# Second norm and RMS sum of squares: work moved from VectorE and TensorE to ScalarE and GpSimd, shared weights split 512 columns at a time

**Profile.** One profiled execution on the slowest core, in us unless ns is written; L12 is line 12 of the kernel. 1 busy time (PEld: TensorE's weight loads), 2 busy tenths in 40 slices (PEclk: granted clock), 3 DMA queues, 4 the chain that ended last, 5 costly groups with the idle time before them and its releaser, 6 DMA issues.

```text
span 373.8 us, 12932 instructions
## 1 busy us (share of the span) xinstructions
PE 362.9 (97%) x4978; PEld 315.0 (84%) x4983; DVE 280.2 (75%) x561; ACT 218.6 (58%) x453; POOL 200.8 (54%) x193
## 2 busy tenths in 40 slices
PE   8989998999999989999999999999999999999996
PEld 4546555778888769899999999999999999999995
DVE  7996388999899985579976987777777675555543
ACT  5688667677677755648276746555555634333222
POOL 2000003978778785311364687868767787674240
PEclk9999999999999999999999999999999999999999
DMA  8956031000197007999425465574685865665443
GB/s 265 375 63 60 2 134 37 2 4 30 32 353 184 31 31 265 330 336 271 88 92 108 104 110 104 95 118 88 104 109 91 100 101 103 100 114 77 70 58 113
DMA packets 53043, 45.35 MB, mean 121 GB/s; under 512 B 31524, under 2 KB 46996, under 8 KB 52856
## 3 DMA queue, kind: packets, MB, share of 16 engines
q1 hardware_dynamic: 43048, 32.09, 32.5%
q0 software_dynamic: 7488, 10.27, 18.2%
q10 hardware_dynamic: 2448, 2.18, 1.8%
HBM read 27.60 MB, written 10.49 MB: 102 GB/s over the span
## 4 chain that ended last, share of the span: by engine, by line
PE 72%; POOL 13%; DVE 7%; issue 5%; ACT 3%; ACTq 0%; POOLq 0%; DVEq 0%
PE ps L1630 37%; PE ps L1648 18%; PE ps L1413 7%; POOL tmp L554 3%; POOL tmp L558 2%; POOL tmp L575 2%; PE ps L1399 2%; POOL h2s L579 2%; POOL tmp L573 2%; POOL wx L563 2%; PE ps L1341 2%; DVE st L937 1%; PE ps L1533 1%; PE ps L1361 1%; DVE tmp L1254 1%
## 5 line engine op out<-in xcount | busy, mean ns | idle before, releaser
L1630 PE MATMUL ps<-tmp,wx 128*128 128x128 bf16 x1776 | 105.5, 219 | 0.0
L1630 PEld LDWEIGHTS ps<-tmp,wx 128*128 (+1 forms) x1776 | 102.3, 98 | 0.9 <-issue 0.2
L611 POOL DMA_INDIRECT out<-tmp,dk x39 | 72.0, 1846 | 38.0 <-SPq L515 32.5
L857 ACT ACTIVATE tmp<-tmp 128x512 bf16<-128x512 f32 x55 | 34.6, 629 | 80.8 <-PE ps L1648 61.6
L1648 PE MATMUL ps<-wx,tmp 128*128 (+1 forms) x660 | 80.7, 273 | 0.2 <-DVE tmp L1260 0.2
L1648 PEld LDWEIGHTS ps<-wx,tmp 128*128 128x128 bf16 x660 | 62.2, 98 | 6.9 <-DVE tmp L1260 0.5
L1254 DVE TENSOR_TENSOR tmp<-ps,tmp 128x512 f32<-128x512 f32 x55 | 37.9, 689 | 37.7 <-PE ps L1630 32.1
L1630 PE MATMUL ps<-w_hl,wx 128*128 128x128 bf16 x864 | 51.3, 219 | 0.9 <-ACT tmp L846 0.9
L606 POOL DMA_INDIRECT tmp<-h2rows,src_i x39 | 42.1, 1081 | 16.7 <-issue 10.8
L1630 PEld LDWEIGHTS ps<-w_hl,wx 128*128 (+1 forms) x864 | 49.6, 98 | 1.4 <-issue 1.0
L1260 DVE TENSOR_TENSOR tmp<-tmp 128x512 bf16<-128x512 f32 x55 | 38.3, 696 | 10.1 <-ACT tmp L857 9.9
(11 more groups left out here) (194 smaller groups left out, 555.2 us busy)
## 6 DMA issues: line engine op xcount, KB each, us to landing
wx<-in_wexp SPq DMA_DIRECT2D x26, 512.0 KB, 5.4
xres<-in_x SPq DMA_DIRECT2D x4, 512.0 KB, 6.6
h2rows<-h2s ACTq DMA_DIRECT2D x16, 128.0 KB, 3.4
out<-h2s SPq DMA_DIRECT2D x12, 128.0 KB, 2.1
h2s<-in_wmod SPq DMA_DIRECT2D x1, 1024.0 KB, 9.5
wx<-decay_rows SPq DMA_DIRECT2D x16, 64.0 KB
modr<-mod_rows SPq DMA_DIRECT2D x1, 1024.0 KB, 4.4
wx<-in_wqkvu SPq DMA_DIRECT2D x1, 768.0 KB, 6.8
```

The source lines that it names most:

```text
L611: e.indirect_dma_start(t["out"], bass.IndirectOffsetOnAxis(ap=dst_i[:, j:j + 1], axis=0), yb[(NA + j) % 2], None, compute_op=ALU.add).then ...
L857: e.activation(hs[p][:, 0:FF], hf[p], ACT.Copy).then_inc(s["inner_high"], 1)
L1630: ins = e.matmul(half(bank, m * P), weight(at_, weights(part, w) + k * FF + m * P, P), xT[f % NXT][:, (2 * a + k) * P:(2 * a + k + 1) * P] ...
```

**Starting point.**

- median of 3 runs: 378.85 us (378.01 to 379.61)
- the profiled execution's own time: 375.64 us
- its span: 373.8 us
- granted TensorE clock: 1.0 of full speed
- TensorE products busy: 362.9 us, 97%
- TensorE weight loads busy: 315.0 us, 84%
- VectorE busy: 280.2 us, 75%
- ScalarE busy: 218.6 us, 58%
- VectorE busy between 110 and 120 us of the span: 9.72 of 10 us
- GpSimd busy: 200.8 us, 54%

**Task.**

```python
def _layernorm(x, axis=-1, eps=1e-05):
    m = jnp.mean(x, axis=axis, keepdims=True)
    v = jnp.var(x, axis=axis, keepdims=True)
    return (x - m) / jnp.sqrt(v + eps)
...
h = _layernorm(x) * (1 + ca) + sa
# attention: blocks of 32, 16 heads of 16, decayed state kv
    o = o * jax.lax.rsqrt(jnp.mean(o * o, axis=-1, keepdims=True) + EPS)
    o = u * o
    return o @ W_out.T
x = x + ga * attention(h)
h = _layernorm(x) * (1 + cb) + sb
# feed-forward: a shared gated MLP, and 8 experts, top 2 per token
    out = out + silu(h @ gate[e].T) * (h @ up[e].T) @ down[e].T * comb[:, e]
x = x + gb * (out + shared)
```

**Change tried.** GpSimd adds the squares of the two feature blocks of a tile, and TensorE multiplies the sum by the matrix of ones once, where it multiplied both blocks. In the second norm ScalarE makes the negative of the root, VectorE takes the reciprocal of both in one operation, and ScalarE makes the shift (mean times the negative inverse), which VectorE made before. For the last tile VectorE makes the normalised rows, and ScalarE runs a silu of one column in its place. The shared expert's weights are split in eight parts of 512 columns, in steps 2, 3 and 9 to 14, where there were four of 1024 in steps 2, 9, 11 and 13.

```diff
--- before.py
+++ after.py
@@ -40,7 +40,7 @@
 
 BY_PE = (3, 4, 5, 6, 7, NA)
 
-PARTS_AT, SCALED_AT = (2, 9, 11, 13), (0, 1, 2, 3)
+PARTS_AT, SCALED_AT = (2, 3, 9, 10, 11, 12, 13, 14), (0, 1, 2, 3)
 COPIES = NH + 7
 PASSES = ((0, 0), (0, 1), (1, 0))
 
@@ -112,7 +112,7 @@
         st2 = sb("st2", [P, 2, 6])
         mv2 = sb("mv2", [P, 2, 2])
 
-        rs2 = sb("rs2", [P, 2, 6])
+        rs2 = sb("rs2", [P, 2, 8])
         logit = sb("logit", [P, NT, NE])
 
         early_rows = h2s[:].rearrange("p t d -> p (t d)").bitcast(f32)
@@ -251,8 +251,8 @@
                  "ln1_stats ln1_moments ln1_root ln1_inverse ln1_shift ln1_rows ln1_turned inputs_high part_low "
                  "projected u_taken v_taken qk_whole qk_high qkvu_high qkvu_low "
                  "q_masked q_summed q_decayed k_turned k_decayed scores weighted values_added "
-                 "kv_product state_made state_masked state_decayed squares y_gated "
-                 "out_product rms_root rms_inverse x1_made ln2_stats ln2_moments ln2_root ln2_inverse "
+                 "kv_product state_made state_masked state_decayed squares squares_summed y_gated "
+                 "out_product rms_root rms_inverse x1_made ln2_stats ln2_moments ln2_root ln2_negative ln2_inverse "
                  "ln2_shift ln2_rows h2_scaled h2_made h2_high h2_low h2_turned h2_taken logit_product "
                  "logits_taken counts_loaded expert_high expert_low "
                  "shared_loaded down_loaded shared_high shared_low routing routing_exp ranks rows_found "
@@ -356,16 +356,20 @@
 
 
 
-        def shared_part(whole_, at_):
-            return whole_, wx[:, at_[0]:at_[0] + PIECE], wx[:, at_[1]:at_[1] + PIECE]
-
-        def both_halves(c):
-            return early_rows.rearrange("p (b c d) -> p b c d", b=B, d=D)[:, :, c:c + 2].rearrange("p b c d -> p b (c d)")
-
-        SHARED_PARTS = [shared_part(both_halves(NC - 4), [SHARED_AT + weights(2, a) for a in range(2)]),
-                        shared_part(both_halves(NC - 2), [SECOND_DOWN + a * PIECE for a in range(2)]),
-                        shared_part(early_stage[:, 0:PIECE], [SHARED_AT + weights(0, a) for a in range(2)]),
-                        shared_part(early_stage[:, PIECE:2 * PIECE], [SHARED_AT + weights(1, a) for a in range(2)])]
+
+        def shared_halves(whole_, at_):
+            return [(whole_[h], *(wx[:, at_[a] + h * PIECE // 2:at_[a] + (h + 1) * PIECE // 2] for a in range(2))) for h in range(2)]
+
+        def down_halves(c):
+            return [early_rows[:, (c + NC * b) * D:(c + 2 + NC * b) * D] for b in range(B)]
+
+        def stage_halves(q):
+            return [early_stage[:, q * PIECE + h * PIECE // 2:q * PIECE + (h + 1) * PIECE // 2] for h in range(2)]
+
+        SHARED_PARTS = [*shared_halves(down_halves(NC - 4), [SHARED_AT + weights(2, a) for a in range(2)]),
+                        *shared_halves(down_halves(NC - 2), [SECOND_DOWN + a * PIECE for a in range(2)]),
+                        *shared_halves(stage_halves(0), [SHARED_AT + weights(0, a) for a in range(2)]),
+                        *shared_halves(stage_halves(1), [SHARED_AT + weights(1, a) for a in range(2)])]
         SHARED_PARTS_AT = PARTS_AT
 
 
@@ -577,6 +581,9 @@
                     tile = tile_of(h)[0]
                     wait(e, "h2_high", h + 1)
                     e.tensor_tensor(h2s[:, tile, D:2 * D], h2[:, h % 2], h2s[:, tile, 0:D], ALU.subtract).then_inc(s["h2_low"], 1)
+                if mine(n - 1):
+                    wait(e, "squares", n)
+                    e.tensor_tensor(sq[:, (n - 1) % 2, 0], sq[:, (n - 1) % 2, 0], sq[:, (n - 1) % 2, 1], ALU.add).then_inc(s["squares_summed"], 1)
 
             def scale_down(b, part):
 
@@ -744,15 +751,17 @@
                 if mine(m):
                     wait(e, "ln2_moments", m + 1)
                     e.activation(rs2[:, m % 2, 2:3], mv2[:, m % 2, 1:2], ACT.Sqrt, bias=epst[:, 0:1]).then_inc(s["ln2_root"], 1)
+                    e.wait_ge(s["ln2_root"], m + 1)
+                    e.activation(rs2[:, m % 2, 3:4], rs2[:, m % 2, 2:3], ACT.Copy, scale=-1.0).then_inc(s["ln2_negative"], 1)
                 if mine(h):
                     wait(e, "h2_made", h + 1)
                     if h == 0:
                         e.wait_ge(s["woutg_made"], B)
 
                     if h == NT - 8:
-                        e.wait_ge(s["shared_low"], 1)
+                        e.wait_ge(s["shared_low"], 2)
                     if h == NT - 4:
-                        e.wait_ge(s["shared_low"], 2)
+                        e.wait_ge(s["shared_low"], 4)
                     e.activation(h2s[:, tile_of(h)[0], 0:D], h2[:, h % 2], ACT.Copy).then_inc(s["h2_high"], 1)
                 if mine(v):
                     wait(e, "values_added", v + 1)
@@ -768,24 +777,27 @@
 
                     wait(e, "out_product", m + 2)
                     e.activation(rs2[:, (m + 1) % 2, 0:1], half(OUT_BANK, D, 1), ACT.Sqrt, scale=1.0 / D, bias=epst[:, 1:2]).then_inc(s["rms_root"], 1)
-                if mine(m):
-                    wait(e, "ln2_shift", m + 1)
+                if m == NT - 1:
+
+                    e.activation(silu_back[:], epst[:, 0:1], ACT.Silu)
+                elif mine(m):
+                    wait(e, "ln2_inverse", m + 1)
+                    e.activation(rs2[:, m % 2, 6:7], mv2[:, m % 2, 0:1], ACT.Copy, scale=rs2[:, m % 2, 5:6]).then_inc(s["ln2_shift"], 1)
+                    e.wait_ge(s["ln2_shift"], m + 1)
                     wait(e, "h2_made", m - 1)
                     e.activation(xn2[:, m % 2], xres[:, tile_of(m)[0]], ACT.Identity,
-                                 scale=rs2[:, m % 2, 3:4], bias=rs2[:, m % 2, 4:5]).then_inc(s["ln2_rows"], 1)
+                                 scale=rs2[:, m % 2, 4:5], bias=rs2[:, m % 2, 6:7]).then_inc(s["ln2_rows"], 1)
                 if n in SHARED_PARTS_AT:
                     whole_, high, _ = SHARED_PARTS[SHARED_PARTS_AT.index(n)]
-                    if n == SHARED_PARTS_AT[0]:
+                    if n in SHARED_PARTS_AT[0:2]:
                         e.wait_ge(s["shared_scaled"], 2)
-                    elif n == SHARED_PARTS_AT[1]:
+                    elif n in SHARED_PARTS_AT[2:4]:
 
                         e.wait_ge(s["second_scaled"], 2)
                         e.wait_ge(s["values_added"], NT // 2)
                         e.wait_ge(s["kv_product"], NT // 2)
                     else:
                         e.wait_ge(s["shared_loaded"], 16 * 2)
-                    if n < SHARED_PARTS_AT[2]:
-                        high, whole_ = (a_.rearrange("p (b n) -> p b n", b=B) if len(a_.shape) == 2 else a_ for a_ in (high, whole_))
                     e.activation(high, whole_, ACT.Copy).then_inc(s["shared_high"], 1)
                 if mine(l):
                     tile = tile_of(l)[0]
@@ -1111,16 +1123,16 @@
                     queries_keys_low(3, (3,))
                 if mine(m):
                     wait(e, "ln2_root", m + 1)
-                    e.reciprocal(rs2[:, q, 3:4], rs2[:, q, 2:3]).then_inc(s["ln2_inverse"], 1)
-                    wait(e, "ln2_inverse", m + 1)
-                    e.scalar_tensor_tensor(out=rs2[:, q, 4:5], in0=mv2[:, q, 0:1], scalar=-1.0, in1=rs2[:, q, 3:4],
-                                           op0=ALU.mult, op1=ALU.mult).then_inc(s["ln2_shift"], 1)
+                    wait(e, "ln2_negative", m + 1)
+                    e.reciprocal(rs2[:, q, 4:6], rs2[:, q, 2:4]).then_inc(s["ln2_inverse"], 1)
+                if m == NT - 1:
+                    e.wait_ge(s["ln2_inverse"], NT)
+                    e.wait_ge(s["h2_made"], m - 1)
+                    e.tensor_scalar(xn2[:, q], xres[:, tile], mv2[:, q, 0:1], rs2[:, q, 4:5], ALU.subtract, ALU.mult).then_inc(s["ln2_rows"], 1)
                 if n - 1 in SHARED_PARTS_AT:
                     x = SHARED_PARTS_AT.index(n - 1)
                     whole_, high, low = SHARED_PARTS[x]
                     e.wait_ge(s["shared_high"], x + 1)
-                    if x < 2:
-                        low, high = (a_.rearrange("p (b n) -> p b n", b=B) for a_ in (low, high))
                     e.tensor_tensor(low, whole_, high, ALU.subtract).then_inc(s["shared_low"], 1)
 
             count = [0]
@@ -1523,12 +1535,11 @@
                 b = r % B
                 if r == 0:
                     e.wait_ge(s["woutg_made"], B)
-                wait(e, "squares", r + 1)
+                wait(e, "squares_summed", r + 1)
                 wait(e, "y_gated", r + 1)
                 wait(e, "x1_made", r)
                 wait(e, "rms_root", r)
-                for k in range(KD):
-                    e.matmul(half(OUT_BANK, D), sq[:, r % 2, k], ones[:], start=k == 0, stop=k == KD - 1)
+                e.matmul(half(OUT_BANK, D), sq[:, r % 2, 0], ones[:], start=True, stop=True)
                 for k in range(KD):
                     ins = e.matmul(half(OUT_BANK, 0, D), yfeat[:, r % 2, k], woutg[:, b, k, :], start=k == 0, stop=k == KD - 1)
```

**Forecast.** The prediction took VectorE to bound the attention steps. Its terms, -1.9 + 0.3 - 0.5 - 0.6 = -2.7 us, were cut by 0.5 for ScalarE's longer path and GpSimd's tight steps to -2.2: 376.7 us, range 374.7 to 379.5.

**Effect.** The edit saved 0.55% of the run time.

The changed kernel takes 376.81 us (median of 20 runs, 374.41 to 380.63); the kernel before took 378.81 us in as many (376.88 to 380.65). The ratio is 0.9945, with a 95% interval of 0.9923 to 0.9966: faster by 2.0 us, and by 1.3 us at the near end of the interval. The medians are of all runs; the ratio leaves out the two of the kernel after that lie over 1.5% above its fastest.

What follows compares the result with a forecast made beforehand.

Steps and rivals of the forecast that it cites:

- VectorE sets the step: Attention stage: VectorE, busy 9.72 of 10 us between 110 and 120 us, was said to bound each step of 5.21 us.
- the split would cost 0.3 us: Shared weights in attention: splitting parts in halves was to cost VectorE 0.05 us more per half, 0.3 us in all.
- the shift frees 0.16 us in each of twelve steps, 1.9 us: Second norm: taking the shift from VectorE was to save 0.16 us per step where VectorE is full, about 1.9 us.
- one TensorE product less saves 0.5 us: Product of squares: about 0.3 us less per tile, hidden behind VectorE except in the last two tiles, 0.5 us.
- GpSimd's add fits into its idle 0.9 us: Attention steps: GpSimd's added sum of 128 elements was to take 0.37 us, within the 0.9 us it idles per step.
- the table load comes 0.6 us earlier: End of attention: ScalarE's load before the first shared silu starts 0.6 us earlier; TensorE's 0.90 us wait shrinks as much.
- The strongest way to a slower kernel: GpSimd and ScalarE make TensorE wait 0.3 us longer in each of fifteen steps; time near 381.5 us; slower given 0.12.

**Why the prediction was right in its total and wrong in its terms.**

The forecast was 376.7 us, 2.2 us less than before; the medians are 376.81 and 378.81 us, 2.0 less. The total was right, most of the terms under it were not, and they cancelled. That is luck: the engine that was said to set the step sets it only where weights are split, and the largest measured gain stood in the sum as a cost.

**The main cause.** The largest part of the gain comes from splitting the shared weights 512 columns at a time. It is read from the attention stretch, from GpSimd's first product to the first feed-forward product behind ScalarE's table load, in one profiled execution of each kernel: 89.85 us before, 87.47 after. The kernel before with the split alone took 1.15 us less. Moving the shift to ScalarE, with the last tile's rows moved to VectorE, took off another 0.91: 0.40 of it is TensorE's shorter wait behind the table load, which the last rows bring with or without the split, and 0.51 is the shift itself. The sum of squares on GpSimd, with one TensorE product in place of two, took off 0.32 on top of both. That is 2.38 in all, and agrees with the 2.0 us of the medians (1.3 to 2.9 by the interval). But with only the shift and the last rows moved the stretch was 0.74 us longer, and with only the sum of squares 0.60 longer. Added up, the three parts alone would make it 0.19 us longer. The change is worth what it is because its parts make room for each other.

**The claim that VectorE sets the step.** Wrong for plain steps, those in which no shared weights are split. The 9.72 of 10 us was read between 110 and 120 us, where a part is split. Between 100 and 110 us VectorE was busy 8.91 of 10 us and waited 0.41 us per step for keys that TensorE turns. TensorE, without a gap, took 5.21 us per step, and with one product of squares less (and the shift gone) the step was 4.98 to 5.00 us. With only that product gone it was 5.03 us, and VectorE was busy 9.72 of 10 us there: each of the two engines limits as soon as the other is relieved.

**The claim that the split would cost 0.3 us.** Wrong in sign; this is the largest miss. The price was taken from VectorE's total, which does rise: two halves of 0.68 us stand where one low half took 1.22, so 0.07 us more per half. But the low half of 1.22 us in one step stuck out by 0.64 us over TensorE's 5.21 us, while one of 0.69 us mostly fills the time in which VectorE waited: 5.32 us per step, and 5.21 once the shift is gone too. ScalarE, which makes the high halves, is held for 0.61 us at a time instead of 1.04.

**The claim that the shift frees 0.16 us in each of twelve steps, 1.9 us.** Wrong as a term. By itself it gained nothing in plain steps, since TensorE set them, and lost in the late ones: behind a high half of 1.04 us ScalarE, with two more operations, made the squares so late that VectorE waited 0.83 us instead of 0.26. Without the last rows' 0.40 us, the shift lengthened the stretch by 1.13 us alone, shortened it by 0.51 with the halves, and by 1.15 with halves and the sum of squares. One reason that it is worth more there is read from the traces: the shift doesn't stay at 0.16 us. As soon as it fell under an operation of GpSimd it lasted until that ended, and in the kernel with the sum of squares and the halves it took 0.42 us on average between 85 and 138 us. In that kernel's plain steps its removal still gave only 0.04 us (5.03 to 4.99), as TensorE sets them; in the steps with a half it gave 0.2 us.

**The claims that one TensorE product less saves 0.5 us, and that GpSimd's add fits into its idle 0.9 us.** With the product taken off and no add the stretch was 1.15 us shorter, over twice the 0.5 us; 0.70 of it came from the plain steps in which the saving was said to be hidden. The add, put to that, cost 1.75 us. GpSimd is full in the first steps, so that in the whole change the first tile's scaled rows came 1.0 us later (14.41 instead of 13.41 us after its first product). And what fits by idle time doesn't fit by contention: the add was estimated at 0.37 us, took 0.45 us by itself and 0.91 beside a low half. The net is +0.60 us alone, +0.31 with the split, -0.32 with split and shift.

**The claim that the table load comes 0.6 us earlier, and TensorE's wait gets shorter by as much.** Right in kind and somewhat too large. ScalarE's load started 0.88 us after the start of the last copy before it, and 0.41 after it with the last rows on VectorE. The one-column silu behind the load takes 0.1 us back, and TensorE's wait fell from 0.90 to 0.50 us. It did so in all three kernels with this edit, and stayed at 0.90 in all others.

**The strongest way to a slower kernel** named contention on GpSimd and ScalarE's longer chain. Both exist: the kernels with only the sum of squares and with only the shift each have a longer stretch, and their traces show both. With the split in place both cost less, and the prediction had the split as a cost.

**What stays open.** With only the shift and the last rows moved, the time was 0.9949 of before (0.9916 to 0.9981) though the attention stretch was 0.74 us longer. All edited kernels also read one flag in the feed-forward part in another way; with that alone changed the ratio was 0.9993 (0.9958 to 1.0028), so it isn't the reason. The part behind attention varied by some 5 us between single executions, so it may have done its share; no run tells. Nor do the times tell whether the sum of squares pays: without it the ratio was 0.9916 (0.9879 to 0.9953), with it 0.9945 (0.9923 to 0.9966). Only the stretch puts 0.32 us on its side, from one execution of each. Sum and shift without the split weren't tried.

**What to carry to other kernels.**

Look for the engine that sets the step in a stretch without the occasional work, and again in one with it; they can be two engines, and then occasional work is cheap in pieces that mostly fit into the idle time of the engine that does it. Where several engines are within some per cent of the step, price each part of a change on top of the others: a part that loses alone can win behind another, and the other way round. When an engine's idle time is to be filled, price the new operation beside what the neighbour runs at that moment, not by its length alone.

**What the runs showed of the hardware.**

A VectorE operation on a single column, the shift, took 0.16 us by itself. Where it started while a GpSimd operation ran that had longer than this to go, it ended with that operation, within 0.03 us: it took 0.41 to 0.48 us in about half of such steps, and 0.20 to 0.62 in all. Its inputs are two tensors in SBUF. The reciprocal of the same column, with one input, took 0.14 to 0.17 us in every kernel, also inside a GpSimd operation. It goes both ways: a GpSimd add took 0.91 instead of 0.45 us beside a low half, and a low half of 1024 columns up to 1.73 instead of 1.22 us. In one pair the order of the starts decided which of the two was held: in the kernel before, the low half started 0.02 us ahead of GpSimd's operation and kept its 1.22 us, while GpSimd's took 1.73 instead of 0.67; with the shift moved GpSimd started 0.02 us ahead, and it was the other way round. The Trainium skill, "SBUF — State Buffer", section "SBUF: two separate sides", describes this: VectorE with two SBUF inputs and a GpSimd operation that reads SBUF take one pair of ports as an exclusive lock, for a whole instruction, and whichever starts first gets it. The trace agrees, in that the small operation ended with GpSimd's and in that the first of this pair kept its time. What was not expected is that the shortest operation of the step becomes nearly three times as long. In the kernel with the sum of squares and the split, moving it off VectorE took 0.2 us off each step with a half part, more than the 0.16 us that it takes where nothing runs beside it.
